# fc2 of two of eight experts as three fp16 products, and the inverse roots in two chains of four tiles

**Trace summary.** How to read it: one execution, slowest core, us unless ns; L and a number is a source line. 1 busy time by engine, 2 the same in 40 slices (tenths; PEclk the granted TensorE clock), 3 DMA queues, 4 the chain that set the end, 5 groups by cost and what they waited for, 6 DMA issues and landing times.

```text
span 188.5 us, 3022 instructions
## 1 busy us (share of the span) xinstructions
PE 178.3 (95%) x1053; PEld 141.8 (75%) x1053; DVE 121.6 (65%) x315; ACT 120.5 (64%) x210; POOL 61.3 (33%) x70
## 2 busy tenths in 40 slices
PE   6699999997999999999999999799999999999992
PEld 6565554545676888889888998688898898889781
DVE  0760799978993798059783259975509541575694
ACT  2343998779986889997962994288496072250240
POOL 6296000474044016008206505630600330606050
PEclk9979999999999999999999999999999999999999
DMA  5899997148892039986999990699490560222635
GB/s 155 286 419 403 376 356 247 30 92 303 182 279 80 22 73 272 244 136 245 307 120 338 258 127 29 216 307 205 139 225 0 177 97 3 28 28 28 149 116 208
DMA packets 30542, 34.43 MB, mean 183 GB/s; under 512 B 9688, under 2 KB 26560, under 8 KB 30528
## 3 DMA queue, kind: packets, MB, share of 16 engines
q1 hardware_dynamic: 26592, 29.78, 54.0%
q0 software_dynamic: 3072, 4.14, 13.8%
q10 hardware_dynamic: 864, 0.33, 0.8%
HBM read 26.94 MB, written 5.26 MB: 171 GB/s over the span
## 4 chain that ended last, share of the span: by engine, by line
PE 79%; DVE 10%; ACT 4%; issue 3%; DMA 2%; DVEq 0%; ACTq 0%
PE bank L1165 26%; PE bank L1151 21%; PE bank L1080 18%; PE bank L1198 3%; PE bank L1189 2%; DMA x_sb<-x 2%; PE bank L1211 2%; PE bank L1044 2%; DVE w L973 1%; PE bank L1199 1%; PE bank L1179 1%; PE bank L1219 1%; DVE w1s L926 1%; DVE g_kept L926 1%; PE bank L1054 1%
## 5 line engine op out<-in xcount | busy, mean ns | idle before, releaser
L1165 PE MATMUL bank<-w,hid 128*128 128x256 f32 x256 | 56.8, 379 | 0.0
L1165 PEld LDWEIGHTS bank<-w,hid 128*128 128x128 f32 x256 | 48.1, 190 | 6.7 <-issue 0.5
L1151 PE MATMUL bank<-slots_t,w1s 128*128 128x256 f16 x384 | 44.4, 272 | 2.4 <-DVE eo L947 1.2
L1151 PEld LDWEIGHTS bank<-slots_t,w1s 128*128 128x128 f16 x384 | 37.3, 99 | 8.2 <-issue 3.3
L576 ACT ACTIVATE hid<-bank,b,fc_back 128x256 f32<-128x256 f32 x64 | 33.8, 574 | 15.0 <-PE bank L1151 12.6
L462 POOL DMA_INDIRECT moe_rows<-eo,row_i x16 | 26.0, 1622 | 50.0 <-DVE eo L947 47.4
L441 POOL DMA_INDIRECT slots<-xn_rows,gather_i x16 | 20.6, 1286 | 52.3 <-DMA slots_t<-slots 37.8
L1080 PE MATMUL bank<-xn_t,win 128*128 128x512 f32 x72 | 34.0, 623 | 0.0
L1080 PEld LDWEIGHTS bank<-xn_t,win 128*128 128x128 f32 x72 | 13.7, 198 | 15.7 <-issue 15.7
L865 DVE SCALAR_TENSOR_TENSOR conv<-bank,taps,conv 128x510 f32<-128x510 f32 (+2 forms) x30 | 21.6, 742 | 4.4 <-ACT conv L536 3.8
L850 DVE SCALAR_TENSOR_TENSOR w1s<-w,to_half,w1s 128x2048 f16<-128x2048 f32 x8 | 18.8, 2347 | 5.5 <-ACT w1s L511 5.5
(11 more groups left out here) (177 smaller groups left out, 202.5 us busy)
## 6 DMA issues: line engine op xcount, KB each, us to landing
w<-fc_w SPq DMA_DIRECT2D x16, 1024.0 KB, 8.5
decays<-decay_rows SPq DMA_DIRECT2D x4, 512.0 KB, 5.9
x_sb<-x SPq DMA_DIRECT2D x2, 512.0 KB, 5.7
moe_rows<-eo SPq DMA_DIRECT2D x2, 512.0 KB, 12.4
b<-fc_b SPq DMA_DIRECT2D x8, 128.0 KB, 9.4
xn_rows<-xh SPq DMA_DIRECT2D x2, 512.0 KB, 7.2
w<-x SPq DMA_DIRECT2D x1, 1024.0 KB, 5.5
w<-moe_rows SPq DMA_DIRECT2D x4, 256.0 KB, 3.4
```

The costliest lines, as they stand in the source:

```text
L1151: last = T.matmul(dst, w1s[:, e % 2, a, k, f * P:(f + 1) * P], slots_t[:, e % 2, b, k, :], start=(k == 0 and (a, b) == PRODUCTS[0]), stop= ...
L1165: last = T.matmul(dst, hid[:, e % 2, f, rows], w2[:, e % 3, f, :], start=(f == 0), stop=(f == FT - 1))
```

**Old kernel.**

| | before |
|---|---|
| time, median of 3 runs | 188.21 us |
| the three runs | 188.21, 189.99, 188.19 us |
| the profiled execution: its time, its span | 189.98 us, 188.5 us |
| TensorE matmul (PE) busy | 178.3 us (95%) |
| TensorE weight loads (PEld) busy | 141.8 us (75%) |
| VectorE (DVE) busy | 121.6 us (65%) |
| ScalarE (ACT) busy | 120.5 us (64%) |
| fc2 matmuls, 256 instructions | 56.8 us |
| fc1 matmuls, 384 instructions | 44.4 us |
| low halves of w1 on VectorE, 8 | 18.8 us |
| high halves of w1 on ScalarE, 8 | 16.0 us |
| squares of w1 on ScalarE, 8 | 15.2 us |

**Reference program.**

```python
h = gelu(einsum("ecd,edh->ech", disp, fc1_w) + fc1_b[:, None, :])     # fc1: 256 -> 1024
eo = einsum("ech,ehd->ecd", h, fc2_w) + fc2_b[:, None, :]             # fc2: 1024 -> 256
...
y = g * rsqrt(mean(g * g, axis=-1, keepdims=True) + EPS) * norm_w     # g: the state-space branch's rows
s = y @ W_out.T
x = x + s * silu(ffn)
```

**Change tried.** For experts 5 and 7 the hidden rows and w2 are each scaled by a power of two and split into a high and a low fp16 half, and fc2 is three products of these. ScalarE squares w2 (for its scale) and makes its high half; VectorE makes both halves of the hidden rows and the low half of w2; the factor that undoes the scales goes into the gate. The halves lie in tiles that are free by then, and `s_out` moves to another. The inverse roots are computed for four tiles at once, at e = 5 and after the loop, and no longer for two tiles at e = 3, 4, 6 and after the loop. New tiles and semaphores are left out of the diff.

```diff
@@ -37,6 +37,7 @@
     Q = CHOICES * TILES
     CAP = CHOICES * TOKENS // EXPERTS
     CH = CAP // P
+    SPLIT = (5, 7)
     PARTS = 2
     SPAN = 512
...
@@ -144,7 +153,15 @@
         onehot = hid[:, 1, :, :].rearrange("p f s -> p (f s)").bitcast(F16).rearrange("p (q s) -> p q s", q=Q)
         x_tok = xn_t[:, :, :].rearrange("p k t -> p (k t)")[:, 0:2 * HT * P].rearrange(
             "p (c h l) -> p c h l", c=2, h=HT)
-        s_out = win[:, :, :].rearrange("p k c -> p (k c)")[:, 0:2 * DM].rearrange("p (t c) -> p t c", c=DM)
+        was_conv = conv[:, :, :].rearrange("p j l -> p (j l)")
+
+        def halves(a):
+            return a.bitcast(F16).rearrange("p (a f c) -> p a f c", a=PARTS, f=FT)
+
+        hids = halves(x_sb[:, :, :].rearrange("p t c -> p (t c)"))
+        w2s = halves(win[:, :, :].rearrange("p k c -> p (k c)")[:, 0:PARTS * FT * DM // 2])
+        s_out = was_conv[:, 4 * SPAN:5 * SPAN].rearrange("p (t c) -> p t c", c=DM)
+        junk2 = was_conv[:, 5 * SPAN:7 * SPAN].bitcast(F16)
         was_xh = xh[:, :, :, :].rearrange("p t a c -> p (t a c)").bitcast(F32)
         g = was_xh[:, 0:HT * SEQ].rearrange("p (h l) -> p h l", h=HT)
         gsq = was_xh[:, HT * SEQ:2 * HT * SEQ].rearrange("p (h l) -> p h l", h=HT)
...
@@ -505,6 +530,19 @@
                 A.activation(junk, w1[:, e % 2, :, :].rearrange("p k f -> p (k f)"), ACT.Square,
                              accum_out=squares[:, e:e + 1]).then_inc(w1_squared, 1)
+            def square_w2(e):
+                act.wait_ge(w2_loaded[e % 3], 16 * (e // 3 + 1))
+                A.activation(junk2, w2[:, e % 3, :, :].rearrange("p f c -> p (f c)"), ACT.Square,
+                             accum_out=squares2[:, e:e + 1]).then_inc(w2_squared, 1)
+
+            def high_w2(e):
+                act.wait_ge(scales_ready, e + 1)
+                if e > SPLIT[0]:
+                    act.wait_ge(fc2_psum, CH * (e - 1))
+                A.activation(w2s[:, 0, :, :].rearrange("p f c -> p (f c)"),
+                             w2[:, e % 3, :, :].rearrange("p f c -> p (f c)"), ACT.Copy,
+                             scale=to_half2[:, e:e + 1]).then_inc(w2_high, 1)
+
             def high_w1(e):
                 act.wait_ge(scales_ready, max(e, 1))
                 act.wait_ge(w1_squared, e + 1)
...
@@ -635,6 +673,8 @@
                     square_g(0)
                 if e + 2 < E:
                     high_w1(e + 2)
+                if e + 1 in SPLIT:
+                    high_w2(e + 1)
                 if e == 2:
                     copy_s(0)
                 if e == 0:
...
@@ -647,6 +687,8 @@
                     square_w1(e + 3)
                 if 1 <= e and e + 1 < E:
                     bias_rows(e + 1)
+                if e + 2 in SPLIT:
+                    square_w2(e + 2)
                 if e in (3, 5):
                     square_g(e // 2)
             copy_x(SEQS - 1)
...
@@ -836,14 +878,55 @@
             def scales(e):
                 one = slice(e, e + 1)
                 dve.wait_ge(sums_psum, e)
+                if e - 1 in SPLIT:
+                    step(V.tensor_scalar(sums2[:, e - 1:e], bank[TRANSPOSED][:, 1:2], TINY, None, ALU.max))
                 V.tensor_scalar(sums[:, one], bank[TRANSPOSED][:, 0:1], b1_total[:, one], TINY, ALU.add, ALU.max
                                 ).then_inc(sums_read, 1)
                 dve.wait_ge(sums_read, e)
+                dve.wait_ge(dve_steps, chained[0])
                 link(V.tensor_scalar(exps[:, one].bitcast(U32), sums[:, one].bitcast(U32), 24, None,
                                      ALU.logical_shift_right))
                 step(power(to_half[:, one], exps[:, one], -1.0, 77))
                 link(power(fc1_back[:, one], exps[:, one], 1.0, -77 - 10))
+                if e - 1 in SPLIT:
+                    second_scales(e - 1)
                 dve.sem_inc(scales_ready, 1)
+
+            def second_scales(e):
+                one = slice(e, e + 1)
+                link(V.tensor_scalar(exps2[:, one].bitcast(U32), sums2[:, one].bitcast(U32), 24, None,
+                                     ALU.logical_shift_right))
+                step(power(to_half2[:, one], exps2[:, one], -1.0, 77))
+                step(power(hid_scale[:, one], exps[:, one], -1.0, 77 - 5))
+                link(V.tensor_tensor(exp_both[:, one].bitcast(I32), exps[:, one].bitcast(I32),
+                                     exps2[:, one].bitcast(I32), ALU.add))
+                link(power(fc2_back[:, one], exp_both[:, one], 1.0, -149))
+                link(V.tensor_scalar(back_gate[:, :, e], slot_gate[:, :, e], fc2_back[:, one], None, ALU.mult))
+
+            def last_scales():
+                e = E - 1
+                dve.wait_ge(sums_psum, E)
+                V.tensor_scalar(sums2[:, e:E], bank[TRANSPOSED][:, 1:2], TINY, None, ALU.max).then_inc(sums_read, 1)
+                dve.wait_ge(sums_read, E)
+                second_scales(e)
+                dve.sem_inc(scales_ready, 1)
+
+            def split_hidden(e):
+                scale = hid_scale[:, e:e + 1]
+                for f in range(0, FT, 2):
+                    two = hid[:, e % 2, f:f + 2, :]
+                    high, low = hids[:, 0, f:f + 2, :], hids[:, 1, f:f + 2, :]
+                    dve.wait_ge(hid_ready, e * FT + f + 2)
+                    V.tensor_scalar(high, two, scale, None, ALU.mult).then_inc(hid_high, 1)
+                    dve.wait_ge(hid_high, (splits_to(e) - 1) * FT // 2 + f // 2 + 1)
+                    V.scalar_tensor_tensor(low, two, scale, high, ALU.mult, ALU.subtract).then_inc(hid_split, 1)
+
+            def low_w2(e):
+                dve.wait_ge(w2_high, splits_to(e))
+                V.scalar_tensor_tensor(w2s[:, 1, :, :].rearrange("p f c -> p (f c)"),
+                                       w2[:, e % 3, :, :].rearrange("p f c -> p (f c)"), to_half2[:, e:e + 1],
+                                       w2s[:, 0, :, :].rearrange("p f c -> p (f c)"),
+                                       ALU.mult, ALU.subtract).then_inc(w2_split, 1)
             def low_w1(e):
                 dve.wait_ge(w1_high, e + 1)
...
@@ -944,15 +1027,15 @@
                 dve.wait_ge(dve_steps, chained[0])
                 for h in range(CH):
                     dve.wait_ge(fc2_psum, e * CH + h + 1)
-                    V.scalar_tensor_tensor(eo[:, u, h, :], bank[FC1_BANKS[h]][:, 0:DM], slot_gate[:, h, e:e + 1],
+                    gate_now = (back_gate if e in SPLIT else slot_gate)[:, h, e:e + 1]
+                    V.scalar_tensor_tensor(eo[:, u, h, :], bank[FC1_BANKS[h]][:, 0:DM], gate_now,
                                            eo[:, u, h, :], ALU.mult, ALU.add).then_inc(eo_ready, 1)
-            def row_scales(b):
-                dve.wait_ge(rows_summed, 2 * b + 2)
-                ms, y_, t_ = (rms[:, k, 2 * b:2 * b + 2] for k in range(3))
-                V.tensor_scalar(ms, ROW_SUMS[:, 2 * b:2 * b + 2], 1.0 / DI, EPS, ALU.mult, ALU.add
-                                ).then_inc(sums_taken, 1)
-                dve.wait_ge(sums_taken, b + 1)
+            def row_scales(first, end):
+                dve.wait_ge(rows_summed, end)
+                ms, y_, t_ = (rms[:, k, first:end] for k in range(3))
+                V.tensor_scalar(ms, ROW_SUMS[:, first:end], 1.0 / DI, EPS, ALU.mult, ALU.add).then_inc(sums_taken, 1)
+                dve.wait_ge(sums_taken, end // 4)
                 link(V.tensor_scalar(y_.bitcast(U32), ms.bitcast(U32), 1, None, ALU.logical_shift_right))
                 link(V.tensor_scalar(y_.bitcast(I32), y_.bitcast(I32), -1.0, float(0x5F3759DF), ALU.mult, ALU.add))
                 for _ in range(3):
...
@@ -1000,16 +1083,22 @@
                     gated(0)
                 if e + 2 < E:
                     scales(e + 2)
+                elif e == E - 2:
+                    last_scales()
+                if e + 1 in SPLIT:
+                    split_hidden(e + 1)
                 if e in (3, 5):
                     gated(b)
-                if e in (3, 4, 6):
-                    row_scales((e - 2) // 2)
+                if e == 5:
+                    row_scales(0, 4)
                 if e == 0:
                     convolve([8, 9])
                 if e == 2:
                     scan_mix(1)
                 if e + 2 < E:
                     low_w1(e + 2)
+                if e + 1 in SPLIT:
+                    low_w2(e + 1)
                 if e == E - 1:
                     finish_mix(b)
                 if e in (2, 3, 5):
...
@@ -1019,7 +1108,7 @@
                     scan_mix((e + 1) // 2)
             gated(SEQS - 1)
             sum_heads(SEQS - 1)
-            row_scales(SEQS - 1)
+            row_scales(4, 8)
             dve.wait_ge(x_reloaded, 16)
             for t in range(6):
                 multiply(t)
...
@@ -1111,10 +1200,14 @@
                 T.matmul(B1_TOTALS, ones[:, :], b1_sum[:, :], start=True, stop=True).then_inc(sums_psum, 1)
             def weight_squares(e):
```

(49 more changed lines are left out.)

**After the run.** New time over old: 1.018, so slower.

| | before | after |
|---|---|---|
| time, median of 4 runs | 189.0 us (188.19 to 189.99) | 192.52 us (191.47 to 193.42) |
| ratio after/before, 95% interval | | 1.018 [1.0125, 1.0239] |
| the profiled execution: its time, its span | 189.98 us, 188.5 us | 191.47 us, 190.0 us |
| PE busy | 178.3 us | 177.8 us |
| DVE busy | 121.6 us | 132.4 us |

The kernel became slower, by 1.8%. The profiled execution of the kernel before ran a part of its projections near 12 us, which the change doesn't touch, at half clock and lost 1.7 us there, and that of the kernel after did not, so the traces (that of the experiment with the chain moved lost 3.4 us in the same way) are compared from the start of fc2 of expert 3 on (111.59 us before, 109.86 us after): 76.9 us to the end before, 80.1 us after.

A forecast was written before the change was run, and what follows sets the result against it. TensorE was taken to bound the second half of the expert loop. The terms -3.2 - 0.7 + 0.9 + 2.6 gave -0.4 us; predicted 187.8 us, range 186.0 to 189.4.

The forecast's parts named there:

- The gain of fc2: fc2 of experts 5 and 7 on TensorE: 7.07 us in fp32 becomes 5.45 us in fp16, 3.2 us for two experts.
- The freed pause ahead of fc1 of expert 5: Taking the 2.3 us chain of inverse roots out of expert 3's stretch frees perhaps 0.7 us of the 1.21 us pause.
- ScalarE's new square of w2: Ahead of fc1 of expert 5, it holds the head sums back once the chain is gone, limiting the freed pause.
- The stall ahead of fc1 of expert 6: VectorE's work ahead of expert 4's rows grows by about 5.5 us, stalling TensorE 0.5 to 1.5 us.
- The hidden halves: VectorE's split of the hidden rows of one expert, estimated at about 4.4 us.
- The stall ahead of fc1 of expert 7: The four-tile chain, 2.3 us, lands there and fc2 ends 1.6 us sooner: a stall of about 2.6 us.
- Expert 7's gain: The 1.6 us saved by fp16 fc2 of expert 7 should stay.
- The strongest way to a slower kernel: Hidden split at 6 us instead of 4.4, stalls adding up, to 189.8 us; slower by over 1% had chance 0.16.

**Why the prediction was wrong.**

The prediction was 187.8 us, a slight gain; measured were 192.52 against 189.0 us, 1.8% slower. The main cause is TensorE's clock. VectorE's work ahead of the expert rows of expert 5 (the chain of inverse roots for four tiles, 2.37 us, now stands there) left TensorE idle for 2.90 us, and behind that pause its granted clock fell from 1.00 to 0.50, so that fc1 of expert 7 and what goes with it took 9.13 us in place of 5.71, 3.4 us lost. With the same pause filled by 24 products whose result nothing uses, and fc1 starting at the same moment, the clock stayed at 1.00, the same stretch took 5.82 us, and the kernel took 188.28 us, as the kernel before (188.25 us beside it). So 3.3 of the 3.4 us are the clock.

Point by point:

- The gain of fc2 was put at 1.6 us for each of two experts: 7.07 us became 5.40 us, 1.67 us each. Right.
- The freed pause ahead of fc1 of expert 5 was put at 0.7 us; the stretch became 1.35 us shorter, and the 1.21 us pause went altogether. ScalarE's new square of w2 was said to hold back the head sums ahead of the expert rows; VectorE did wait 0.98 us for ScalarE there, and TensorE was not held up by it.
- The stall ahead of fc1 of expert 6 was put at 0.5 to 1.5 us, 0.9 in the sum; the pause was 0.81 us, and the stretch grew by 1.27 us. The hidden halves took 4.75 us where 4.4 were estimated.
- The stall ahead of fc1 of expert 7 was put at 2.6 us, since the four-tile chain lands there and fc2 ends sooner; it was 2.90 us. Right in place and nearly in size.
- Expert 7's gain was said to stay; its stretch became 1.66 us shorter. Right.
- The step that failed is the price of that stall in the sum. The words "a stall of about 2.6 us, which eats the gain of expert 5" counted idle time as idle time alone, and fc1 behind it at the pace of the kernel before. The runs showed another 3.4 us behind it, 3.3 of them from the fallen clock. All other terms together came to -0.19 us, against the -0.4 of the sum; that the two are so near is partly luck, as the freed pause gave 0.65 us more than its term and the stretches ahead of fc1 of experts 6 and 7 each cost about 0.4 us more than theirs.
- The strongest way to a slower kernel was said to be a hidden split of 6 us in place of 4.4 with longer stalls, 189.8 us (1.6 us on top of 187.8 would be 189.4). The split took 4.75 us and the stalls were nearly as forecast; the time went beyond that for a reason that the prediction had not among its rivals.

TensorE's clock is told by the Trainium skill, page "TensorE: Matmul & The Clock Gate", section "What's actually happening": a gate lets all or half of the pulses through according to how busy the engine has lately been. The trace agrees: granted clocks of 1.00 and 0.50, and 12 products of fc1 in 1.47 us at the one and, with the split alone, 2.72 us at the other. The section "HAM oscillation — how this bites in real kernels" of the same page of the Trainium skill describes waits between groups of products after which each next group starts slow. Here it was one wait, on VectorE, and one group, whose first half microsecond still ran at full clock.

The order of VectorE's work was the other half. With the chain moved behind the rows of expert 5, nothing else changed, the pause ahead of fc1 of expert 7 was 0.53 us, the clock stayed up and the kernel took 186.59 us, 0.9905 [0.9860, 0.9951] of the kernel before: the change as a whole is then a gain, which the place of twelve small operations turned into a loss. How much of that gain is the fp16 fc2 is not shown, as the kernel before was not run with the chain at that place. The split without the regrouped chain took 192.06 us, with a 2.87 us pause ahead of fc1 of expert 6 and a fallen clock there; the clock cost 1.5 us of that, and the stretch up to that fc1, with its pause, was 3.3 us longer than before; the regrouped chain without the split took 188.44 us, with a pause of 1.23 us ahead of fc1 of expert 7 and no fall.

Not settled is why the clock stayed low for about 6.8 us behind the pause of 2.90 us (3.3 us lost) and, with the split alone, for about 3.4 us behind that of 2.87 us (1.5 us lost).

**What to carry to other kernels.**

When a change makes TensorE faster and another engine busier, look in the timeline for the pause that this opens, and price its own length and, where it is as long as the 2.9 us here, also what the products behind it take at half clock; pauses up to 1.28 us cost no more than themselves here. Put work that nobody waits for yet behind the operation that frees TensorE's banks and not ahead of it; here the place of twelve operations of 2.4 us in all decided between 1.018 and 0.9905 of the time before. Where such a pause can't be removed, filler products without a reader can be tried; they gave back 3.3 us here (the spans of the two profiles are 190.0 and 186.7 us).

**What the hardware showed that was not expected.**

The pauses of 0.53, 0.81, 1.21, 1.23 and 1.28 us left the granted clock of the products behind them at 1.00, those of 2.87 and 2.90 us were followed by 0.50; in the expert loop no run had a pause between 1.28 and 2.87 us. The fall is not tied to the end of the pause: behind the pause of 2.90 us the products ran at full clock for about half a microsecond (granted clock 0.89 in 148 to 150 us) and then at half; behind that of 2.87 us it had begun in the last of the idle time (0.95 in 134 to 136 us, where PE has no instruction). The filler had the same operands over and over, and the clock stayed up all the same. Nor does every fall follow so long a pause: in the profile with the chain moved the clock was at 0.50 from about 10.9 to 17.6 us, and from 1.79 us up to that fall TensorE's longest pause was 0.40 us; what brought it down there is not shown.
